# First attention in 24-row matmuls on four row groups, row maxima head by head with their mask, and the order of the steps and of the constants' matmuls anew

## The chip, the cores and the metric

The kernel runs on all 8 cores of one Trainium2 chip. Each core has four of the 32 sequences of 256 tokens and 128 channels, and no core speaks to another. The metric is the device time of the slowest core, in microseconds. A core has TensorE (matmuls, called PE in the profile, its weight loads PEld), VectorE (DVE), ScalarE (ACT), GpSimd (POOL) and SyncE (SP, which issues the loads and stores).

## What is computed

Four blocks follow each other, each with a residual: routed experts (`x + 0.5 * moe(norm(x))`), a windowed attention, the experts again, a gated network, a second attention with tanh in place of softmax, and the gated network again. The change is in the first attention, whose reference is:

```python
Q = (x @ Wq.T).reshape(B, S, HKV, G, HEAD_DIM)      # 4 groups of 4 heads, 8 channels a head
K = (x @ Wk.T).reshape(B, S, HKV, HEAD_DIM)
V = (x @ Wv.T).reshape(B, S, HKV, HEAD_DIM)
# every query sees the keys at most 128 positions away: K_win, V_win, valid
scores = jnp.einsum('bskgd,bswkd->bskgw', Q, K_win) * scale
scores = jnp.where(valid[None, :, None, None, :], scores, -jnp.inf)
attn = jax.nn.softmax(scores, axis=-1)
out = jnp.einsum('bskgw,bswkd->bskgd', attn, V_win).reshape(B, S, HQ * HEAD_DIM)
return out @ Wo.T
```

The expert block scores each token for 8 experts (three-layer router), gives it to the best two with 40 places each, and sums the experts' outputs by their weights.

## The kernel before

The four sequences of a core are four streams. `ROUND_STEPS` lists the steps of one stream. `schedule()` merges the four lists by the digits of `MERGE` (a digit is the stream whose next step is emitted; 4 is the preparation of weights). It has three strings: up to the first experts, from there to the second experts, and the rest. Every engine walks the same merged list and takes of each step the part that is its own, in order, so a step that waits holds up all that stands behind it on that engine. `bank_plan` gives each step its PSUM banks, from a ring of six that is used in turn; `wait_free` waits until the banks' last user has been read, `wait_full` for the matmuls, `wait_read` for the reader.

A head has 8 channels. For accuracy each query and key is split into a high and a low part, which makes 24 rows a head, kept in a part of 32 partitions (`PART`, `USED`); a 25th row holds the negated row maximum, so that scores come out with it subtracted. `stack_t` (helper L531) brings queries and keys onto the partitions as `qT` and `kT`. `kT` has four copies of the keys, each with three of its four parts zero (the clearing is L1309, the four copies L1157), so that a full 128-row matmul gives one group's scores.

`row_max` (L737, L744; 8 steps a stream) takes scores of 128 queries for four heads: two matmuls of 512 columns, and two of 256 columns that add -1e30 (`far_low`, `far_high`) to keys that are too far. VectorE reduces the 128x1024 scores to four maxima in one operation (L1566). After all eight, `stack_t` runs again with the maxima in it.

`window` (9 steps a stream) is one unit a step: scores of 128 keys for four heads, four matmuls of 256 columns (L759) and the two masks (L767), ScalarE's exponential over 128x1024 into one of two probability buffers a stream (L1091), and two units later (`SKEW`) the values, four f32 matmuls on 32 columns each (L781, two records a matmul). The ninth step takes the last two units' values. ScalarE copies out two sums a stream as 128x512 (L948); `context_t` transposes them in eight pieces and VectorE divides (L1589, L1593). The second attention's `resonance` steps (L911 scores, L924 values) have 24-row matmuls on row groups of 32 partitions already, two of them side by side.

In the expert block, `combine` (L692) multiplies the tokens' shares by the experts' outputs over 320 places in chunks of 128, 128 and 64 rows. `stay_awake` (L539) emits matmuls of constants, 41 in all, before a few steps; their results are overwritten. `down` (L846) is the gated network's last matmul, 128 rows throughout.

## Time and profile before

| what | us |
|---|---|
| median of 3 runs (357.07 to 393.91) | 357.72 |
| the profiled execution | 356.38 |
| its span on the slowest core, 6 | 354.3 |
| the spans of the other cores | 347.8 to 354.2 |

The span reaches from the first to the last instruction; the rest of the execution lies around it. The page gives for each engine the time in which it was busy. Durations of matmuls overlap in the pipeline, so what one costs is read from start to start. Times in the timeline are microseconds from the span's start.

### The profile page before, as it was taken

What the parts mean: (1) busy time and instruction counts of PE and PEld (TensorE: products, weight loads), DVE (VectorE), ACT (ScalarE), POOL (GpSimd) and SP (SyncE); (2) the same over time, 40 slices, a digit from 0 to 9 for tenths busy, and PEclk for the clock granted to TensorE, in tenths of its full rate; (3) what the DMA queues carried; (4) which work ended last, traced back from release to release, by engine and by line L of the source; (5) the groups of instructions that cost most, each with busy time, mean ns of one, the idle gap of its engine ahead of it and who ended that gap; (6) DMA issues with size and microseconds to landing.
All of it is one profiled execution on the core that took longest, in us unless ns stands there. A gap on an engine that the chain in (4) does not pass through costs nothing.

```text
span 354.3 us, 7037 instructions; the slowest of 8 cores (347.8 to 354.3 us)
## 1 busy us (share of the span) xinstructions
PE 328.5 (93%) x2649; PEld 260.3 (73%) x2649; DVE 211.9 (60%) x633; ACT 184.1 (52%) x399; POOL 74.2 (21%) x162
## 2 busy tenths in 40 slices
PE   2699999999889999999999999899979999999996
PEld 1499878987566557666699986897968686556585
DVE  2675488358878776403485569535887941344585
ACT  2446423262693355677764522244234569999721
POOL 5110215003500000000100104501156553602000
PEclk9989999999999999999999999999989959999999
DMA  7980000000000000000000000000000000000001
GB/s 174 324 302 25 3 1 2 2 1 0 2 0 2 0 3 0 2 2 2 0 3 0 2 2 0 2 2 2 0 2 0 1 2 2 0 3 2 2 15 45
DMA packets 3216, 8.24 MB, mean 23 GB/s; under 512 B 240, under 2 KB 2416, under 8 KB 2800
## 3 DMA queue, kind: packets, MB, share of 16 engines
q1 hardware_dynamic: 3184, 7.81, 7.1%
q8 instruction: 21, 0.34, 0.4%
q14 instruction: 11, 0.09, 0.1%
HBM read 7.28 MB, written 0.52 MB: 22 GB/s over the span
## 4 chain that ended last, share of the span: by engine, by line
PE 68%; DVE 12%; ACT 10%; issue 4%; DMA 3%; POOL 2%; SPq 0%; DVEq 0%; ACTq 0%; POOLq 0%
PE psum L551 6%; PE psum L552 6%; PE psum L554 6%; PE psum L666 5%; PE psum L781 5%; PE psum L759 5%; PE psum L692 4%; PE psum L531 4%; PE psum L523 4%; PE psum L737 3%; PE psum L654 3%; DMA x<-x_dram 3%; PE psum L846 2%; ACT hid L1091 2%; PE psum L767 2%
## 5 line engine op out<-in xcount | busy, mean ns | idle before, releaser
L1233 POOL TENSOR_TENSOR rstd<-var_eps,minus_half 128x2 f32<-128x2 f32 (+1 forms) x24 | 19.2, 801 | 182.5 <-DVE var_eps L1345 182.2
L1566 DVE TENSOR_REDUCE big_r<-psum 128x4 fp32r<-128x1024 f32 x32 | 37.9, 1221 | 14.3 <-PE psum L744 14.3
L551 PE MATMUL psum<-big_r,rW_halves 128*128 128x256 f32 x128 | 37.6, 294 | 3.3 <-DVE big_r L1387 3.3
L552 PE MATMUL psum<-big_r,rW_halves 128*128 128x256 f32 x128 | 36.4, 285 | 0.0
L554 PE MATMUL psum<-big_r,rW_halves 128*128 128x256 f32 x128 | 36.3, 284 | 0.0
L551 PEld LDWEIGHTS psum<-big_r,rW_halves 128*128 128x128 f32 x128 | 24.6, 192 | 3.9 <-DVE rW_halves L1402 3.1
L737 PE MATMUL psum<-kT_r,qT_r 128*128 128x512 f32 x64 | 22.8, 438 | 3.0 <-ACT kT_r L1157 1.0
L554 PEld LDWEIGHTS psum<-big_r,rW_halves 128*128 128x128 f32 x128 | 24.7, 193 | 0.0
L552 PEld LDWEIGHTS psum<-big_r,rW_halves 128*128 128x128 f32 x128 | 24.7, 193 | 0.0
L759 PE MATMUL psum<-qT_r,kT_r 128*128 128x256 f32 x128 | 23.0, 302 | 0.0
L1091 ACT ACTIVATE hid<-psum 128x1024 f32<-128x1024 f32 x16 | 16.4, 1024 | 12.7 <-PE psum L781 11.4
L1040 ACT ACTIVATE hid<-psum,w_small 128x160 f32<-128x160 f32 x32 | 10.0, 394 | 23.6 <-PE psum L654 23.6
L1364 DVE TENSOR_SCALAR xn<-x,mean_var,rstd 128x128 f32<-128x128 f32 x48 | 17.2, 446 | 6.8 <-POOL rstd L1233 6.6
L531 PEld LDWEIGHTS psum<-ident_r,big_r 128*128 128x128 f32 x136 | 17.8, 208 | 4.5 <-DVE value_pads L1655 2.1
L666 PE MATMUL psum<-hid,w_expert 128*128 128x160 f32 x128 | 19.5, 300 | 1.4 <-DVE hid L1509 1.4
L531 PE MATMUL psum<-ident_r,big_r 128*128 128x128 f32 x136 | 19.4, 296 | 1.4 <-DVE value_pads L1655 1.1
L1006 ACT ACTIVATE hid<-psum,w_small 128x256 f32<-128x256 f32 x16 | 7.6, 473 | 24.6 <-PE psum L554 24.4
L654 PE MATMUL psum<-kT,w_expert 128*128 128x160 f32 x128 | 19.4, 299 | 0.0
L666 PEld LDWEIGHTS psum<-hid,w_expert 128*128 128x128 f32 x128 | 18.0, 190 | 1.9 <-issue 1.3
L759 PEld LDWEIGHTS psum<-qT_r,kT_r 128*128 128x128 f32 x128 | 17.2, 190 | 2.8 <-issue 2.5
L523 PE MATMUL psum<-ident,xn 128*128 128x128 f32 x48 | 11.3, 316 | 8.6 <-DVE xn L1364 8.5
L654 PEld LDWEIGHTS psum<-kT,w_expert 128*128 128x128 f32 x128 | 18.0, 190 | 0.4 <-issue 0.4
(213 smaller groups left out, 825.2 us busy)
## 6 DMA issues: line engine op xcount, KB each, us to landing
w_expert<-w_expert_dram SPq DMA_DIRECT2D x2, 2048.0 KB, 19.0
kT<-w_router_dram SPq DMA_DIRECT2D x1, 1024.0 KB, 7.8
qT<-w_quantised_dram SPq DMA_DIRECT2D x1, 576.0 KB, 23.1
w_dense<-w_dense_dram SPq DMA_DIRECT2D x1, 544.0 KB, 22.3
x<-x_dram SPq DMA_DIRECT2D x4, 128.0 KB, 9.5
out_dram<-x SPq DMA_DIRECT2D x4, 128.0 KB, 2.0
kT<-w_router_dram SPq DMA_DIRECT2D x1, 256.0 KB, 4.4
w_small<-w_small_dram SPq DMA_DIRECT2D x1, 105.5 KB, 4.6
```

Source lines behind the costliest of these rows:

```text
L523: last = pe.transpose(cols(step, s, n, i, t * P, (t + 1) * P), src(t), ident[:, :])
L531: last = pe.matmul(cols(step, s, n, i, t * P, (t + 1) * P), src(t), ident_r[:, :], start=(t == 0), stop=True, skip_group_check=True)
L551: pe.matmul(o, weights[0], high, start=start, stop=False)
L552: pe.matmul(o, weights[1], high, start=False, stop=False)
L554: return pe.matmul(o, weights[0], low, start=False, stop=stop)
L654: last = pe.matmul(expert_hidden(s, n, i, c), W["eW1"][:, i, c * P:(c + 1) * P], slotT[:, i, :, :].rearrange("p b c -> p (b c)"), start=Tr ...
L666: last = pe.matmul(cols("experts", s, n, e // EG, e % EG * SLOT4, (e % EG + 1) * SLOT4), W["eW2"][:, e, c, :], hh[:, e, c, :], start=(c == ...
L737: pe.matmul(cols("row_max", s, n, 0, g // 2 * PSF, (g // 2 + 1) * PSF), qT[s][:, m, t * P:(t + 1) * P], kT[s][:, g:g + 2, b * SEQ:(b + 1) ...
L759: pe.matmul(cols("window", s, n, 0, g * SEQ, (g + 1) * SEQ), kT[s][:, g, b * SEQ + k * P:b * SEQ + (k + 1) * P], qT[s][:, j, b * SEQ:(b + ...
L1091: act.activation(probs_of(step, s, n), cols(step, s, n, 0, 0, 2 * PSF).rearrange("p (g q) -> p g q", g=4), func, scale=scale, bias=bias).t ...
L1233: pool.tensor_tensor(rstd[s][:, 0:rows, :], var_eps[s][:, 0:rows, :], minus_half[:, 0:rows, :], ALU.pow) \
L1566: dve.tensor_reduce(qs[s][:, t, 4 * m:4 * m + 4, USED:USED + 1], cols("row_max", s, n, 0, 0, 2 * PSF).rearrange("p (g k) -> p g k", g=KV), ...
```

## The change

On TensorE, `row_max` and the scores of `window` become four matmuls each, of 24 or 25 rows and 256 columns, on row groups of 32 partitions, two groups in a step (`heads_of_part`); keys are kept once. The mask matmuls go. The maxima's mask is added on VectorE, in the operation that takes the maximum, one a head (four of 128x256 a step, written back in place to PSUM). The windows' mask becomes a select on GpSimd over the exponentials (4 x 128 elements a partition), which zeroes those too far, and the values wait for it. The four groups of a unit lie in four column parts of one sum, so the sums are half as wide and `context_t` has four transposes and one division.

`attention` is shared by both attentions; a step whose predecessor on TensorE ended with values takes its own values first (`values_go_first`). Chunks of places become three of 128 rows, the third overlapping the second, with zeros in the repeated outputs (`REPEATED`); `share_t`, `slots` and `combine` use them whole. `begin` replaces `stay_awake`: it waits for the banks, emits constants' matmuls by a list with 31 of them, and the step's other waits come behind it. `MERGE` is another order. The x of all streams is loaded ahead of the second router's weights. Some constants are made during the first `choose` on GpSimd and no longer at the start. The rows of `Wo` are permuted on the host to the new order of heads.

```diff
-CHUNKS = [(c, min(P, SLOTS - c)) for c in range(0, SLOTS, P)]
+CHUNKS = [min(c, SLOTS - P) for c in range(0, SLOTS, P)]
+REPEATED = len(CHUNKS) * P - SLOTS
...
 
 MERGE = (
-    ("0040144001210321020132113134222201200312103203323213321300133123"),
-    ("044100013124013302232103102300021002300210110202201012022032011021302023233212132332110102313123"
-     "3212122032031231303103121301203103332021231023210331203321301322310013131310123"),
-    ("020020123021120210202023032130231301330201020001223212031220230000121202101112113021321013323031"
-     "1331310312133313233230231313"),
+    ("0024012424042030122130012312130213122102330113031320030312113332"),
+    ("410020410322041033213020310030100230201202001022222002030123012121023212123021231013123131231331"
+     "0020321321332103312031201311220130123331113130201201132120333230332011320310332"),
+    ("021002201201202012023023031230231303310210021000222120313020302200122010221110113212302111333023"
+     "1133103331131323133130132323"),
 )
...
+
+IDLE_MATMULS = {
+    ("logits_sum", 3, 0): 1, ("prefix", 3, 0): 3, ("experts", 0, 0): 3, ("combine", 0, 0): 3,
+    ("qkv", 0, 0): 2, ("stack_t", 0, 0): 3, ("norm_t", 2, 1): 1, ("logits_sum", 3, 1): 1, ("prefix", 3, 1): 3,
+    ("experts", 0, 1): 2, ("norm_t", 0, 3): 2, ("norm_t", 2, 3): 1, ("combine", 3, 1): 2, ("norm_t2", 0, 0): 1,
+    ("stack1_t", 0, 0): 3,
+}
 
...
+def heads_of_part(n):
+    half, pair = n // 2, n % 2
+    return [(2 * gg + jj, 2 * pair + gg, 2 * half + jj) for jj in range(2) for gg in range(2)]
...
+def values_go_first(steps):
+    first, in_columns = set(), False
     for step, s, n in steps:
-        if step == "experts":
-            at[(step, s, n)] = IDLE_MATMULS[step]
-            for one in ("prefix", "dispatch"):
-                at[last[one]] = IDLE_MATMULS[one]
-        elif step in ("router2", "stack1_t") and step not in last:
-            at[(step, s, n)] = IDLE_MATMULS[step]
-        last[step] = (step, s, n)
-    return at
+        if step in ("window", "resonance"):
+            if SKEW <= n < UNITS:
+                if in_columns:
+                    first.add((step, s, n))
+                in_columns = not in_columns
+            else:
+                in_columns = n == UNITS
+        elif step in ON_TENSOR:
+            in_columns = False
+    return first
 def units_of_part(n, skew):
...
+                    load_x(one)
                 load("router2")
-                load_x(1)
-                for one in range(2, STREAMS):
-                    load_x(one)
                 for pack in ("expert1", "expert2", "dense", "quantised"):
...
+                def begin(step, s, n, i):
+                    wait_free(pe, step, s, n, i)
+                    first = E // EG if step == "experts" else 0
+                    for _ in range(IDLE_MATMULS.get((step, s, n), 0) if i == first else 0):
+                        pe.matmul(cols(step, s, n, i, 0, PSF), ident_b[:, :],
+                                  ones_b[:, None, :].to_broadcast([P, PSF // P, P]), start=True, stop=True,
+                                  skip_group_check=True)
...
                 def row_max(s, n):
+                    t, heads = n // 4, heads_of_part(n % 4)
+                    begin("row_max", s, n, 0)
                     if n == 0:
                         for j in range(3):
                             wait_read(pe, "stack_t", s, 0, j)
-                        pe.wait_ge(k_zero[s], 1)
-                    t, m = n // 4, n % 4
-                    b, k = t // TS, t % TS
-                    wait_free(pe, "row_max", s, n, 0)
-                    for g in range(0, KV, 2):
-                        pe.matmul(cols("row_max", s, n, 0, g // 2 * PSF, (g // 2 + 1) * PSF),
-                                  qT[s][:, m, t * P:(t + 1) * P], kT[s][:, g:g + 2, b * SEQ:(b + 1) * SEQ],
-                                  start=True, stop=False, skip_group_check=True)
-                    for half in range(2):
-                        o = cols("row_max", s, n, 0, half * PSF, (half + 1) * PSF) \
-                            .rearrange("p (g k) -> p g k", g=2)[:, :, (1 - k) * P:(2 - k) * P]
-                        far = (far_low if k == 0 else far_high)[:, None, :].to_broadcast([P, 2, P])
-                        last = pe.matmul(o, ident_b[:, :], far, start=False, stop=True,
-                                         skip_group_check=True)
+                    for at, g, m in heads:
+                        rows = slice(g * PART, g * PART + USED)
+                        last = pe.matmul(cols("row_max", s, n, 0, at * SEQ, (at + 1) * SEQ),
+                                         qT[s][rows, m, t * P:(t + 1) * P], kT[s][rows, 0, 0:SEQ],
+                                         start=True, stop=True)
                     last.then_inc(full("row_max", s, n, 0), 1)
+                def window_scores(s, n):
+                    k, heads = n % 2, heads_of_part(n // 2)
+                    begin("window", s, n, 0)
+                    if n == 0:
+                        for i in range(2):
+                            wait_read(pe, "stack_t", s, 1, i)
+                    for at, g, j in heads:
+                        rows = slice(g * PART, g * PART + USED + 1)
+                        last = pe.matmul(cols("window", s, n, 0, at * SEQ, (at + 1) * SEQ),
+                                         kT[s][rows, 0, k * P:(k + 1) * P], qT[s][rows, j, 0:SEQ],
+                                         start=True, stop=True)
+                    last.then_inc(full("window", s, n, 0), 1)
+                def window_values(s, u):
+                    k, heads = u % 2, heads_of_part(u // 2)
+                    sums = ("window", s, u - u % 4, 1)
+                    if u % 4 == 0:
+                        begin(*sums)
+                    pe.wait_ge(probs_masked[s], u + 1)
+                    pr = probs_of("window", s, u)
+                    for at, g, j in heads:
+                        vv = v0[s][:, k, g % 2, g // 2:g // 2 + 2, :].rearrange("p b d -> p (b d)")
+                        last = pe.matmul(cols(*sums, 0, SEQ)[at * PART:(at + 1) * PART, :], vv, pr[:, at, :],
+                                         start=(u % 4 == 0), stop=(u % 4 == 3), skip_group_check=True)
+                    last.then_inc(full(*sums) if u % 4 == 3 else probs_used[s], 1)
+                def attention(step, s, n, scores, values):
+                    if n < SKEW:
+                        scores(s, n)
+                    elif n == UNITS:
+                        for u in range(UNITS - SKEW, UNITS):
+                            values(s, u)
+                    elif (step, s, n) in VALUES_FIRST:
+                        values(s, n - SKEW)
+                        scores(s, n)
+                    else:
+                        scores(s, n)
+                        values(s, n - SKEW)
...
-                            copy_out(step, s, u - 3, 1, ctxT[s][:, u // 4, :], 0, PSF)
+                            copy_out(step, s, u - 3, 1, ctxT[s][:, u // 4, :], 0, SEQ)
...
-                        act.wait_ge(k_zero[s], 1)
-                        wait_full(act, "stack_t", s, n, 2)
-                        for g in range(KV):
-                            rows = slice(g * PART, (g + 1) * PART)
-                            last = act.activation(kT[s][rows, g, :], cols("stack_t", s, n, 2, 0, TOK)[rows, :], ACT.Copy)
-                        last.then_inc(read("stack_t", s, n, 2), 1)
+                        copy_out("stack_t", s, n, 2, kT[s][:, 0, :], 0, TOK)
...
+                    if (s, n) == (0, 0):
+                        chained(pool.memset(too_far, 0.0))
+                        for t, step in ((0, -1), (1, 1)):
+                            other = too_far[:, t, (1 - t) * P:(2 - t) * P]
+                            const(pool.affine_select(out=other, in_=other, compare_op=ALU.is_ge, fill=MASKED,
+                                                     base=0, pattern=[[step, P]], channel_multiplier=-step))
+                    if n == 0:
+                        const(pool.memset(eo[s][0:REPEATED, :, len(CHUNKS) - 1, :], 0.0))
+                        chained(pool.memset(v0[s][:, :, :, :, :], 0.0))
+                        for t in range(NT):
+                            const(pool.memset(v0[s][:, t, :, 0:3:2, HD:HD + 1], 1.0))
...
-                    pool.memset(kT[s][:, :, :].bitcast(F32), 0.0).then_inc(k_zero[s], 1)
+                def window(s, n):
+                    if n == UNITS:
+                        return
+                    k = n % 2
+                    step = 2 * k - 1
+                    other = probs_of("window", s, n)[:, :, (1 - k) * P:(2 - k) * P]
+                    wait_read(pool, "window", s, n, 0)
+                    pool.affine_select(out=other, in_=other, compare_op=ALU.is_ge, fill=0.0, base=0,
+                                       pattern=[[0, KV], [step, P]], channel_multiplier=-step) \
+                        .then_inc(probs_masked[s], 1)
...
-                    t, m = n // 4, n % 4
+                    t, heads = n // 4, heads_of_part(n % 4)
+                    dve.wait_ge(consts_done, CONSTS + LATER_CONSTS)
                     wait_full(dve, "row_max", s, n, 0)
-                    dve.tensor_reduce(qs[s][:, t, 4 * m:4 * m + 4, USED:USED + 1],
-                                      cols("row_max", s, n, 0, 0, 2 * PSF).rearrange("p (g k) -> p g k", g=KV),
-                                      AX.X, ALU.max, negate=True).then_inc(read("row_max", s, n, 0), 1)
+                    for at, g, m in heads:
+                        ps = cols("row_max", s, n, 0, at * SEQ, (at + 1) * SEQ)
+                        last = dve.tensor_tensor_reduce(ps, ps, too_far[:, t, :], -1.0, HIGHEST, ALU.add, ALU.min,
+                                                        qs[s][:, t, 4 * m + g, USED:USED + 1])
+                    last.then_inc(read("row_max", s, n, 0), 1)
                 def sums(step, s, n):
```

## Rows read from the trace of the kernel before

**Rows 1.** The page, busy time of each engine, its share and instructions.

```profile
PE 328.5 (93%) x2649; PEld 260.3 (73%) x2649; DVE 211.9 (60%) x633; ACT 184.1 (52%) x399; POOL 74.2 (21%) x162
```

**Rows 2.** Stages: window, length, busy time (instructions) by engine, granted clock, DMA share, GB/s.

```profile
77.70:93.80 16.10, 14.93 (x88) 11.55 (x88) 12.18 (x45) 8.28 (x31) 7.47 (x20) 1.00 0.00 1
93.80:149.10 55.30, 52.69 (x394) 33.79 (x394) 40.24 (x47) 29.64 (x55) 0.61 (x1) 1.00 0.00 1
149.10:182.00 32.90, 32.90 (x329) 22.61 (x329) 10.74 (x41) 25.92 (x41) 1.45 (x2) 1.00 0.01 2
...
290.00:340.00 50.00, 48.14 (x502) 30.35 (x501) 20.68 (x62) 42.51 (x64) 12.99 (x38) 0.96 0.01 1
```

**Rows 3.** Groups of instructions: busy us, mean ns of one, idle before.

```profile
L1566 DVE TENSOR_REDUCE big_r<-psum 128x4 fp32r<-128x1024 f32 x32 | 37.9, 1221 | 14.3 <-PE psum L744 14.3
```

**Rows 4.** Timeline, TensorE, maxima and a window step: start, us, what.

```profile
113.06 0.71 PE L737 MATMUL psum<-kT_r,qT_r 128*128 128x512 f32 x2
...
113.76 0.71 PE L737 MATMUL psum<-kT_r,qT_r 128*128 128x512 f32 x2
...
114.46 0.72 PE L759 MATMUL psum<-qT_r,kT_r 128*128 128x256 f32 x4
...
115.35 0.64 PE L781 MATMUL psum<-probs,v 128*32 128x256 f32 x8
...
115.92 0.73 PE L737 MATMUL psum<-kT_r,qT_r 128*128 128x512 f32 x2
```

**Rows 5.** Timeline, TensorE, second attention.

```profile
322.26 0.75 PE L911 MATMUL psum<-qT_r,kT_r 24*128 24x256 f32 x8 [0.16 <-issue]
...
322.94 0.64 PE L924 MATMUL psum<-probs,value_pads 128*32 128x256 f32 x8
...
323.51 0.50 PE L911 MATMUL psum<-qT_r,kT_r 24*128 24x256 f32 x4
...
323.94 0.64 PE L924 MATMUL psum<-hid,value_pads 128*32 128x256 f32 x8
...
325.40 0.64 PE L924 MATMUL psum<-shareT,value_pads 128*32 128x256 f32 x8
...
325.86 0.61 PE L924 MATMUL psum<-probs,value_pads 128*32 128x256 f32 x8
```

**Rows 6.** VectorE: two rows of the timeline, two groups.

```profile
15.19 0.48 DVE L1382 TENSOR_SCALAR big<-psum,w_small 128x256 f32<-128x256 f32 x1
15.59 0.47 DVE L1382 TENSOR_SCALAR big_r<-psum,w_small 128x256 fp32r<-128x256 f32 x1
...
L1610 DVE TENSOR_TENSOR big<-hid,psum 128x256 f32<-128x256 f32 x24 | 10.1, 421 | 0.8
...
L1454 DVE MATCH_VALUE_LOAD top_at<-top,small 128x8 f32 x16 | 1.3, 82 | 0.3
```

**Rows 7.** ScalarE, groups and two operations of tiles (ns min/median/max).

```profile
L1091 ACT ACTIVATE hid<-psum 128x1024 f32<-128x1024 f32 x16 | 16.4, 1024 | 12.7 <-PE psum L781 11.4 <-PE psum L767 1.3
...
L948 ACT ACTIVATE big<-psum x8: 590/592/650, 125.0 to 179.3; 128x512 f32<-128x512 f32 x8
...
L948 ACT ACTIVATE xnT<-psum x8: 376/383/385, 83.4 to 292.9; 128x256 f32<-128x256 f32 x8
```

**Rows 8.** Timeline, GpSimd, a select at the start.

```profile
3.05 0.29 POOL L1216 TENSOR_SCALAR_AFFINE_SELECT far_low<-far_low 128x128 bf16<-128x128 bf16 x1
```

**Rows 9.** The chain that ended last: start, us, what.

```profile
77.77 4.27 PE psum L692 x24
...
340.66 2.90 PE psum L846 x24
```

**Rows 10.** Timeline, TensorE at the start.

```profile
10.22 2.55 PE L539 MATMUL psum<-ones_b,ident_b 128*128 128x512 bf16 x10
...
15.42 0.36 PE L551 MATMUL psum<-big_r,rW_halves 128*128 128x256 f32 x1 [2.64 <-DVE big_r L1387]
```

**Rows 11.** A stretch as in rows 2.

```profile
284.00:288.00 4.00, 4.00 (x20) 4.00 (x21) 2.33 (x6) 2.05 (x3) 2.75 (x6) 0.50 0.02 4
```

316 lines of the change are left out of this document (134 added, 182 removed).

## The prediction

> **What bounds the kernel now.** I read the page first. TensorE is busy for 328.5 of 354.3 us [rows 1], so at first sight any matmul removed is time won. Busy time alone doesn't say that, so I cut the span into stages by the first and last row maximum and by the last exponential of the first attention [rows 2]. The reader is to see four of them. From 77.7 to 93.8 the combines end and the attention is prepared. From 93.8 to 149.1 the 32 row maxima are taken: TensorE is busy for 52.7 of 55.3 us, but VectorE for 40.2, and 37.9 of those are the row maxima alone [rows 3], whose engine waited for TensorE for 14.3 us. From 149.1 to 182 TensorE has no idle time at all, while ScalarE is busy for 25.9 of 32.9. From 290 to 340, in the second attention, TensorE has 48.1 and ScalarE 42.5 of 50. So TensorE is the bound, and in each attention stage another engine stands close behind it: VectorE with the maxima, ScalarE with the exponentials.
>
> Then I read the timeline for start-to-start times, since durations of pipelined matmuls overlap. One row maximum costs TensorE 0.70 us (113.06 to 113.76). One window step is scores with masks 0.89 and values 0.57, together 1.46 us (114.46, 115.35, 115.92) [rows 4]. A step that has scores and masks alone streams the columns of a row maximum, so I give it 0.70 too. The second attention already has the form that the first is given: four 24-row score matmuls take 0.43 us when values follow (323.51 to 323.94); eight take 0.68 (322.26 to 322.94), so four that are followed by more of their kind take 0.25; values take 0.57 when scores follow (322.94 to 323.51) and 0.46 when values follow (325.40 to 325.86) [rows 5].
>
> **The change, part by part.** *Scores and masks on TensorE.* A row maximum falls from 0.70 to 0.25 or 0.43, I take 0.27. A window step falls from 1.46 to 0.43 + 0.57 = 1.00. Two score steps and two value steps in the order scores, values, values, scores cost about 0.3 less than in alternation (0.43 + 0.46 + 0.57 + 0.25 = 1.71 against 2.00). By the new order string five such pairs arise in the first attention and nine in the second. Scores and masks followed by values take 0.89, the same columns followed by a full-array matmul 0.70 [rows 4]. The Trainium skill, "TensorEngine Tiling (Array Packing)", Key Properties, says that a change of tiling mode drains the array; by that rule the 0.19 between them is the cost of a switch, the trace agrees, and the sum would be the same, since the 0.3 comes from rows that hold their switches.
>
> *Row maxima on VectorE.* One reduction of 128x1024 (1.22 us alone, 37.9 / 32 = 1.18 each in the union [rows 3]) becomes four operations of 128x256, each with one PSUM and one SBUF input, an output in PSUM and a result accumulated into one element. No row shows this operation. Lower bound: a 128x256 operation with two inputs lasts 0.42, and its start-to-start is about 0.08 less than it lasts, as the pair at 15.19 and 15.59 shows for one that lasts 0.48 (start-to-start 0.40) [rows 6]; so 0.34 a head, 1.36 in all. Upper bound: 0.42 without overlap and the 0.08 of the small state instruction beside FIND_INDEX8 [rows 6] for reading out the accumulator: 0.50, or 2.0 in all. I take 0.40 a head, 1.6 in all, the start-to-start of the nearest PSUM row. So VectorE gets 32 x 0.42 = 13 us more work, where it had 14.3 us idle.
>
> From 93.8 to 149.1 this decides. VectorE after: 32 x 1.6 = 51.2, plus what else it does there (40.2 - 37.9 = 2.3, and about 1.0 for the heads' split of one more stream that the new order puts into it), 54.5 us. TensorE after: 52.7 - 32 x 0.43 = 38.9; the windows in this stretch change from 15 scores and 12 values (12 x 1.46 + 3 x 0.70 = 19.6) to 19 and 17 (17 x 1.00 + 2 x 0.25 = 17.5), and one context gives back 0.4: 36.4. So VectorE sets this stretch, and it takes 54.5 for 55.3: **-0.8**. What TensorE saves there is idle time, except that four scores and five values more have been done by its end. The Trainium skill, "TensorEngine Tiling (Array Packing)", PSUM Bottleneck, warns of this: tiling makes TensorE faster and not the emptying of PSUM. By that rule the maxima's gain on TensorE is worth nothing, which is the sum's answer as well; the rows before carry it.
>
> *From the last row maximum to the end of the windows.* Left are 13 scores and 15 values where there were 17 and 20. TensorE: 17 x 1.46 + 3 x 0.43 = 26.1 before; after, 13 x 1.00 + 2 x 0.43 - 5 x 0.3 = 12.4. Three contexts with four transposes instead of eight give 1.3 (0.1 each). 32.9 becomes 17.9. But ScalarE has 25.9 - 4 x 1.02 = 21.8 left, less 1.3 since six copies of context are half as wide (0.59 to 0.38 each) [rows 7]: 20.5. It ends the stretch, and the mask on GpSimd adds one pass at the end of the chain. A 128x128 select took 0.29 [rows 8]; the new one has 512 elements a partition, so between 0.29 and four times that, 1.18. I take 0.8, nearer the upper end since the elements are four times as many. 21.3 us: **-11.6**. The 32 selects (26 us) are otherwise covered, as GpSimd is busy for 0.6 and 1.5 us in these two stretches [rows 2]; each of them stands two steps ahead of its values, and if that cover is gone, values wait on TensorE with all that is queued behind them.
>
> *Combines.* Every third matmul has 64 rows now and gets 128, padded with zeros. 24 records took 4.27 us in the combine and 2.90 in down, whose matmuls are the same 128x128 f32 without a short one [rows 9]. Of 96 records half lie in each block: 48 x (0.178 - 0.121) = **-2.7** before the attention, where TensorE has 1.2 idle of 16.1, and -2.7 again after 241.
>
> *Start.* TensorE fills 10.22 to 15.42 with constants' matmuls and idleness [rows 10] while the second router's weights come. The new order puts a second stream's router there (12 matmuls, 1.4 us at full clock) and loads x of three streams first, 384 KB, which delays those weights. Gain between 0 and 3; I take **-1.0**.
>
> *Last block.* -2.7 from combines; nine pairs x 0.3 = 2.7, of which I count half, 1.4, since ScalarE is close [rows 2]; the constants' matmuls fall from 41 to 31 and stand where TensorE waits, 0.3. Together **-4.4**.
>
> At nothing I cost the four copies of keys that become one (ScalarE, covered by VectorE in the same stretch), the memset of keys that goes, and the constants that move behind the first choice: GpSimd has room there. The smaller copy and division of contexts are in the sums or covered. No wait is added to SP's queue apart from the order of loads.
>
> Sum: 1.0 + 2.7 + 0.8 + 11.6 + 4.4 = 20.5. The profiled execution took 356.4 us (span 354.3), so 335.9; the median of the runs shown, 357.7, lies 1.3 above it, and I predict 337 us.
>
> **Rivals.** *Cheap heads.* If a head costs 0.34, the stretch of maxima takes 32 x 1.36 + 3.3 = 46.8 (-8.5); with TensorE's whole saving later (-15.0) and in the last block (-5.7) the time is 325. For it: operations overlap at their ends [rows 6]. Against: ScalarE's 20.5 us don't shrink. Chance 0.25.
>
> *The clock falls.* TensorE would be idle for a third of the stretch of maxima. In 284 to 288 the granted clock was 0.50, the 1.2 GHz level, though its matmuls filled the time [rows 11]. If it stays low from first to last maximum, 36.4 becomes 72.8, 18.3 more than VectorE's 54.5, and the time is 355. Against: the same core kept 1.00 from 77.7 to 93.8 with gaps [rows 2]. Chance 0.10.
>
> *The masks' chain.* With two probability buffers a stream's cycle of two units is exponential 1.02 [rows 7], select up to 1.18, values 0.57 and hand-overs. Where one stream runs alone TensorE waits some 0.5 us a step; over 13 steps that is 6.5 us and the time is 344. For it: TensorE takes values in order. Against: two streams mostly alternate. Chance 0.10.
>
> *Slower: the head's operation runs at half rate.* If reading and writing PSUM at once takes two cycles an element, a head costs 256 elements more at the reduction's 1.19 ns each (1221 / 1024 [rows 3]), 0.40 + 0.30 = 0.70, and the maxima 128 x 0.30 = 38 us: 375. It is no gain from 0.56 a head on (20.5 / 128 more than 0.40) and decides for slower by 2% from 0.62. Against it: with one SBUF and one PSUM input the multiply at L1610 takes 0.42 [rows 6]; but its output is in SBUF. The Trainium skill, "Vector Engine (DVE) Microarchitecture Reference", Points that are easy to get wrong, says that two SBUF sources which are not bf16 halve the rate of such forms; here one source is in PSUM, so by the rule the time would not be halved, and no row shows it. Chance 0.08.
>
> **How the numbers follow.** Forecast 0.47 (own range 329 to 346), cheap heads 0.25, clock 0.10, chain 0.10, half rate 0.08. Range 318 to 352: down past 325 by the 3 us of the start and ScalarE's copies, up past the chain and most of the upper bound for a head (2.0 in all gives 12.8 more, 350). It leaves out the half rate, the full clock case and little else. About 2% (7 us) is what a measurement can tell from no change. Faster: all of the first two but 0.01, 0.09 of the chain, 0.02 of the clock: 0.82. Slower: 0.07 of half rate. Same: 0.11.
>
> **What would show it.** Right: VectorE nearly without gaps from the first to the last maximum and at 1.6 us each; TensorE at 0.43 + 0.57 a window step; the stretch behind it near 21 us with ScalarE full; combines at 0.12 a record. Wrong: heads far from 0.40, TensorE waiting for GpSimd's selects, granted clock below 1.00 amid the maxima, or a router block that grew by what the attention gave.

## The result, and the profile after

The changed kernel takes 366.16 us (median of 4 runs, 365.09 to 366.84), the kernel before took 358.26 on the same chip: a ratio of 1.023, interval 1.019 to 1.027. It is slower, by 1.9 to 2.7%, so it stays open whether by more than 2%; 337 us was forecast. Any kernel has now and then an execution in a slower state, as one of 393.91 us among the four of the kernel before, and ratios here leave these out, while medians and ranges take in all. The page of the slowest core, busy time and the rows of tenths:

```profile
PE 330.3 (91%) x2559; PEld 261.3 (72%) x2559; DVE 223.5 (61%) x845; ACT 181.2 (50%) x387; POOL 90.8 (25%) x197
...
PE   0599998999799799998999999899998899999996
...
PEclk9969998999955555658559999999999968999999
```

TensorE shows 90 matmuls fewer (2559 for 2649 [rows 1]) and is busy for 1.8 us longer. The last row says why: in the slices from 100 to 190 us, the time of the maxima and the windows, the clock granted to it reads 5 or 6 tenths but for one slice, near 0.50, the 1.2 GHz level. Before it read 9 in all of them. All eight cores show it:

```profile
core 0: 361.1 us, clock 0.868
...
core 5: 358.0 us, clock 0.886
...
core 7: 364.5 us, clock 0.860
```

before, the cores had 0.976 to 0.995. The windows view, core 7 (columns as in [rows 2]: busy time of each engine and its instructions, then the granted clock, the DMA share and GB/s):

```profile
96.00:100.00 4.00, 2.09 (x16) 1.25 (x14) 4.00 (x23) 1.37 (x8) 0.41 (x4) 0.94 0.02 4
100.00:145.00 45.00, 40.72 (x242) 28.40 (x242) 33.72 (x174) 19.64 (x37) 6.35 (x10) 0.50 0.00 1
...
165.00:170.00 5.00, 4.39 (x44) 2.85 (x44) 2.69 (x13) 3.56 (x5) 1.27 (x2) 1.00 0.00 0
170.00:190.00 20.00, 19.67 (x139) 10.40 (x140) 4.19 (x17) 12.44 (x17) 8.35 (x13) 0.53 0.01 2
195.00:220.00 25.00, 25.00 (x226) 24.09 (x225) 15.11 (x47) 12.20 (x32) 2.00 (x3) 1.00 0.01 2
```

From 96 to 100 TensorE is busy for half of the time, as VectorE holds it up; then the clock is at 0.50, and from 195 on, in the routers, at 1.00 again. Before, 93.8 to 182 stood at 1.00 throughout [rows 2]. At the lower clock the attention's own matmuls cost (timeline of TensorE):

```profile
126.39 0.79 PE L772 MATMUL psum<-qT_r,kT_r 25*128 25x256 f32 x4 [0.74 <-DVE big_r L1600]
127.11 1.08 PE L787 MATMUL psum<-hid,v 128*32 128x256 f32 x8
127.97 1.08 PE L787 MATMUL psum<-probs,v 128*32 128x256 f32 x8
```

Scores take 0.72 from start to start when values follow, and values 0.86 when values follow, where the second attention before had 0.43 and 0.46 [rows 5].

The groups that answer to [rows 3] and [rows 8], VectorE's from first to last maximum, GpSimd's of the whole span:

```profile
L1600 DVE CUSTOM_DVE_ANT_0 psum<-psum,kT 128x256 f32<-128x256 f32 x128 | 50.0, 462 | 17.1 <-PE psum L758 17.0
L1600 DVE DVE_READ_ACCUMULATOR2_ANT big_r<- 128x1 fp32r x128 | 18.5, 144 | 0.0
...
L1339 POOL TENSOR_SCALAR_AFFINE_SELECT hid<-hid 128x512 f32<-128x512 f32 x16 | 10.2, 634 | 23.2 <-ACT hid L1115 23.2
```

VectorE waited 17.0 us for TensorE in the stretch in which it was to have no gap.

The stages are told below by five marks: the first matmul of the first experts, TensorE's first row maximum, the end of the last maximum on VectorE, the end of the last exponential of the first attention, and the first matmul of the second experts. Each is a time in a timeline. Core 5 of the kernel before is the one that had nearly the full clock (0.995), so it stands beside core 6, the slowest.

| stage, us | before, core 6 | before, core 5 | after, core 7 |
|---|---|---|---|
| to the first experts | 55.9 | 53.6 | 61.0 |
| to the first row maximum | 36.0 | 36.0 | 33.7 |
| maxima | 57.2 | 57.2 | 72.1 |
| to the last exponential | 27.9 | 27.9 | 23.7 |
| to the second experts | 41.9 | 41.9 | 42.5 |
| to the end | 135.4 | 131.2 | 131.5 |
| span | 354.3 | 347.8 | 364.5 |

### The profile page after: what moved, and what is told of

Its sections match the earlier page's. It is cut to its first block, busy times and chain, and to the rows that moved or that the text cites. A ratio compares the mean times of both kernels' runs of the same rounds, so it can differ in the third digit from the quotient of the medians.

```text
span 364.5 us, 7144 instructions; the slowest of 8 cores (358.0 to 364.5 us)
## 1 busy us (share of the span) xinstructions
PE 330.3 (91%) x2559; PEld 261.3 (72%) x2559; DVE 223.5 (61%) x845; ACT 181.2 (50%) x387; POOL 90.8 (25%) x197
## 4 chain that ended last, share of the span: by engine, by line
PE 66%; DVE 16%; ACT 7%; issue 4%; POOL 3%; DMA 3%; SPq 1%; DVEq 0%; ACTq 0%; POOLq 0%
PE psum L787 7%; PE psum L559 6%; PE psum L571 6%; PE psum L572 6%; PE psum L574 6%; PE psum L687 5%; PE psum L675 4%; PE psum L772 4%; PE psum L944 4%; DVE psum L1600 3%; PE psum L758 3%; PE psum L930 3%; DMA kT<-w_router_dram 3%; PE psum L551 2%; PE psum L714 2%
## 5 line engine op out<-in xcount | busy, mean ns | idle before, releaser
L1600 DVE CUSTOM_DVE_ANT_0 psum<-psum,kT 128x256 f32<-128x256 f32 x128 | 50.0, 462 | 17.1 <-PE psum L758 17.0
L559 PEld LDWEIGHTS psum<-ident_r,big_r 128*128 128x128 f32 x136 | 23.4, 262 | 3.4 <-issue 2.9
L559 PE MATMUL psum<-ident_r,big_r 128*128 128x128 f32 x136 | 25.2, 352 | 0.5 <-DVE big_r L1681 0.4
L571 PEld LDWEIGHTS psum<-big_r,rW_halves 128*128 128x128 f32 x128 | 25.2, 197 | 0.4 <-issue 0.4
L758 PE MATMUL psum<-kT_r,qT_r 24*128 24x256 f32 x128 | 22.5, 454 | 3.1 <-DVE big_r L1600 2.9
L572 PEld LDWEIGHTS psum<-big_r,rW_halves 128*128 128x128 f32 x128 | 25.1, 196 | 0.0
L574 PEld LDWEIGHTS psum<-big_r,rW_halves 128*128 128x128 f32 x128 | 25.0, 195 | 0.0
L758 PEld LDWEIGHTS psum<-kT_r,qT_r 24*128 24x128 f32 x128 | 14.6, 279 | 14.5 <-issue 7.0
L1396 DVE TENSOR_SCALAR xn<-x,mean_var,rstd 128x128 f32<-128x128 f32 x48 | 15.2, 363 | 15.8 <-POOL rstd L1244 15.8
L772 PE MATMUL psum<-qT_r,kT_r 25*128 25x256 f32 x128 | 20.5, 434 | 3.1 <-DVE big_r L1600 2.0
L772 PEld LDWEIGHTS psum<-qT_r,kT_r 25*128 25x128 f32 x128 | 14.3, 284 | 11.2 <-issue 6.7
## 6 DMA issues: line engine op xcount, KB each, us to landing
w_expert<-w_expert_dram SPq DMA_DIRECT2D x2, 2048.0 KB, 18.8
```

The lines of the kernel that those rows point to most:

```text
L559: last = pe.matmul(cols(step, s, n, i, t * P, (t + 1) * P), src(t), ident_r[:, :], start=(t == 0), stop=True, skip_group_check=True)
L571: pe.matmul(o, weights[0], high, start=start, stop=False)
L572: pe.matmul(o, weights[1], high, start=False, stop=False)
L574: return pe.matmul(o, weights[0], low, start=False, stop=stop)
L758: last = pe.matmul(cols("row_max", s, n, 0, at * SEQ, (at + 1) * SEQ), qT[s][rows, m, t * P:(t + 1) * P], kT[s][rows, 0, 0:SEQ], start=Tru ...
L772: last = pe.matmul(cols("window", s, n, 0, at * SEQ, (at + 1) * SEQ), kT[s][rows, 0, k * P:(k + 1) * P], qT[s][rows, j, 0:SEQ], start=True ...
```

## Experiments

Two theories were set against each other first. *Gaps*: VectorE's longer work in the maxima makes TensorE wait, and the waits bring the clock down. *Narrow*: TensorE's clock falls, or stays down, because its matmuls use 24 or 25 rows and no longer the whole array. The rival to both was that the time is VectorE's own, whatever the clock.

**No gaps: constants' matmuls ahead of every step of the attention.**

```diff
+IDLE_MATMULS.update({("row_max", s, n): 1 for s in range(STREAMS) for n in range(8)})
+IDLE_MATMULS.update({("window", s, n): 1 for s in range(STREAMS) for n in range(UNITS)})
```

> The changed kernel with one constants' matmul of 512 columns over the whole array ahead of every row maximum and every window step (64 more, 0.21 us each at full clock, 13.4 us of TensorE). In the changed kernel the granted clock is 0.5 from 100 to 190 us. Clock theory (the low clock is what costs the time): the clock stays near 1.0, the stretch of maxima falls from 71 to about 55 us (VectorE's 32 x 1.53 + 3), the windows behind it from 24 to about 21, and the time from 366 to about 347. Vector theory (the chain of VectorE sets the stretch, whatever the clock): the maxima stay at 70 us, and the time is 366 to 370. If the clock does not rise although the array is used more, the time grows by twice 13 us, to about 390.

394.36 us (384.88 to 402.46). Windows of the slowest core, and of core 5:

```profile
95.00:100.00 5.00, 3.69 (x23) 2.23 (x21) 4.92 (x28) 2.14 (x12) 0.00 (x0) 0.96 0.00 0
100.00:205.00 105.00, 105.00 (x511) 54.69 (x511) 49.70 (x246) 36.74 (x54) 15.92 (x25) 0.50 0.00 1
...
100.00:205.00 105.00, 104.07 (x692) 57.97 (x692) 57.56 (x272) 51.58 (x87) 21.76 (x34) 0.72 0.00 1
```

On the slowest core TensorE had no idle time at all for 105 us, and the clock was at 0.50 for all of it. So it stays down without waits. Whether they start the fall is not told by this, since this run too had a wait ahead of it. The full-width constants between the narrow matmuls didn't lift it there. On the others it came back earlier: core 5 was low for 61 of these us, and between 85 and 215 us the cores were low for 55 to 109 us, where the kernel after had 82 to 96.

The Trainium skill, "TensorE: Matmul & The Clock Gate", What's actually happening, says that the clock is given by how busy TensorE has been. By that rule this run should have ended the low clock; the trace of the slowest core differs, with 105.00 us busy of 105.00 at 0.50, and the measurement decides: being busy was not enough here.

**VectorE's work as before, TensorE's as after**: one reduction of 128x1024 a step, with the mask of the maxima left out.

```diff
-                    for at, g, m in heads:
-                        ps = cols("row_max", s, n, 0, at * SEQ, (at + 1) * SEQ)
-                        last = dve.tensor_tensor_reduce(ps, ps, too_far[:, t, :], -1.0, HIGHEST, ALU.add, ALU.min,
-                                                        qs[s][:, t, 4 * m + g, USED:USED + 1])
+                    dve.tensor_reduce(..., cols("row_max", s, n, 0, 0, 2 * PSF).rearrange("p (g m k) -> p g m k", g=2, m=2),
+                                      AX.X, ALU.max, negate=True).then_inc(read("row_max", s, n, 0), 1)
```

> The changed kernel with one reduction of 128x1024 a step in place of the four heads' operations; the maxima's mask is left out. VectorE's work a step falls from 1.53 to about 1.18 us, so TensorE is hardly held up any more. Gaps theory (the clock fell because TensorE waited for VectorE): the clock stays near 1.0 and the maxima take about 45 us; time about 335. Narrow theory (24-row matmuls and values on 32 columns do not hold the clock, gaps or not): the clock falls as before to 0.5 amid the maxima, TensorE's half-rate work sets the stretch, 60 to 70 us; time 355 to 366.

355.81 us (354.46 and 357.16), with the clock still low, on the slowest core for some 70 us and on the eight cores for 38 to 75; the slowest core, maxima and windows:

```profile
93.50:157.00 63.50, 58.16 (x428) 37.21 (x428) 41.65 (x49) 32.40 (x60) 13.23 (x28) 0.65 0.00 1
157.00:183.50 26.50, 26.42 (x178) 15.29 (x175) 5.04 (x20) 15.98 (x20) 8.99 (x14) 0.50 0.01 2
```

Here VectorE waits (busy 41.65 of 63.50), TensorE has little idle time, and the clock is at half for 44 of the 63.5 us (which makes a mean of 0.65) and then for all 26.5. So it falls and stays low without VectorE's longer work. The time is 10 us below the 366 of the kernel after; as the clock was low for less time too, that is no price of VectorE's work alone.

**The other way round**: the kernel before, with every reduction done twice.

```diff
+                    dve.tensor_reduce(rden[s][:, t, m, :, None],
+                                      cols("row_max", s, n, 0, 0, 2 * PSF).rearrange("p (g k) -> p g k", g=KV),
+                                      AX.X, ALU.max, negate=True)
```

> The kernel before, with every reduction of the row maxima done twice (the first into a scratch tile), so VectorE has some 2.35 us a step against 0.70 of TensorE with whole-array matmuls. The stretch of maxima takes about 32 x 2.35 = 75 us for 55 before, so the time is near 378 by either theory. Gaps theory: with TensorE waiting a third of that time the granted clock falls to 0.5 there. Narrow theory: whole-array matmuls hold it at 1.0 in spite of the gaps.

386.74 us, one run, where 378 was expected. The first 68 of the 87 us of maxima on the slowest core, and the clock of the whole span:

```profile
92.00:160.00 68.00, 51.29 (x286) 30.47 (x286) 61.19 (x66) 24.04 (x54) 2.79 (x9) 0.85 0.00 1
```

```profile
PEclk9989999999866889999999999999996985999999
```

TensorE idles for a quarter of 68 us. The clock dips amid that, for 3 to 14 us at a time and 17 to 24 in all on the eight cores, and comes back while the gaps go on. So gaps alone lower it too, but with whole-array scores it doesn't stay low.

**The start alone put back**: first order string, order of loads and constants' matmuls up to the first experts.

```diff
                 load("small")
+                load("router2")
                 for one in range(1, STREAMS):
                     load_x(one)
-                load("router2")
```

> The changed kernel with the start of the kernel before: its first order string, its order of loads (the second router's weights ahead of the other three x) and its constants' matmuls up to the first experts. In the changed kernel the first experts begin 5.1 us later than before. If that is the work of order and loads, this gives back 4 to 5 us: about 361. If it comes from the constants made later on GpSimd or the waits placed behind the banks, under 1 us: 365 to 366.

363.68 us, ratio to before 1.018 (1.013 to 1.024). On core 5 the first experts begin at 53.6, where the kernel after had 58.7 on that core. Of these 5.1 us the time got 2.5, half of what was expected: the median of all cores' spans fell by 3.8, from 361.9 to 358.1, and the slowest core sat at a clock of 0.854, where the kernel after had 0.860.

**Whole-array scores in the kernel after.** The same four matmuls of 256 columns, now over 128 rows, in the maxima and the windows. A score is then a sum over four heads, so the kernel doesn't compute the reference; ScalarE scales its exponent by a quarter.

```diff
-                        rows = slice(g * PART, g * PART + USED)
+                        rows = slice(0, P)
...
-                        rows = slice(g * PART, g * PART + USED + 1)
+                        rows = slice(0, P)
```

> The kernel after, with the score matmuls of both the maxima and the windows contracting over all 128 rows instead of 24 or 25 (same four matmuls of 256 columns in each step, same order, same vector and GpSimd work; the scores are then sums over four heads and the output is not the reference's, and the exponent is scaled by a quarter). Narrow theory (the clock falls at the waits of 96 to 100 us, and 24-row matmuls do not bring it back where whole-array ones do, as in the kernel before with doubled reductions): the granted clock is back at 1.00 within some 5 to 15 us after the fall, the stretch of maxima lasts 55 to 58 us for 71.3, the windows 21 for 23.8, and the time is 346 to 350 us for 366. Rival (the waits for VectorE keep it low, whatever the rows): the low stretch stays 70 to 95 us long and the time is 364 to 370.

359.69 us (352.6 to 361.7, 9 runs). Cores had 0.938 to 0.990 for 0.860 to 0.886. Core 7 kept nearly the whole clock and had a span of 345.7. Its maxima and windows, and what VectorE waited for in the maxima (us in total, times, longest):

```profile
93.00:158.00 65.00, 54.57 (x432) 40.62 (x432) 54.10 (x274) 32.49 (x61) 13.23 (x28) 0.97 0.00 1
158.00:176.00 18.00, 17.25 (x178) 12.19 (x177) 5.91 (x23) 15.23 (x21) 9.02 (x15) 1.00 0.01 2
```

```profile
DVE psum L1600 <- PE psum L758: 10.3, 14, 1.6
```

The order, the columns and VectorE's work are those of the kernel after, whose clock stayed low for 82 to 96 us; here it was low for 3 to 17 us up to the second experts, with TensorE idle for 10.4 of 65 us. So the form of the score matmuls decides whether it stays down. That form is two things, the 24 or 25 rows and the row groups, and no run took them apart; the scores' values differ as well, and the last experiment speaks against these as the cause. VectorE's work is no rival any more: it is the same, and the maxima took 64.8 us for 72.1. The expected 346 to 350 was missed for the slowest core: five cores lie within 345.7 to 350.6. Of the three others two had a low stretch of 31 us in the second attention, which has narrow matmuls in every kernel; the other six had 3 to 10 us there. And the maxima took 64.8 us, not 55 to 58: VectorE did its 54.1 us of work, which is the forecast's 54.5, but waited 10.3 for TensorE, as is taken up below.

**The windows alone made whole**, with the same change of what is computed.

```diff
-                        rows = slice(g * PART, g * PART + USED + 1)
+                        rows = slice(0, P)
```

> The kernel after with only the window scores contracting over all 128 rows (sums over four heads, so the output is not the reference's; exponent scaled by a quarter); the row maxima stay in 24-row matmuls. Windows are interleaved with the maxima from the first stream on. If the narrow maxima alone let the clock fall and the whole-array windows bring it back: low for 15 to 40 us in place of 75, time 358 to 363. If the two together are needed to lift it: low as in the kernel after, 364 to 368. If either one is enough to keep it up: low for under 15 us, 350 to 360 as with both.

362.69 us (360.94 to 365.11), ratio to before 1.015 (1.007 to 1.022). The slowest core:

```profile
93.10:165.20 72.10, 66.17 (x432) 45.32 (x432) 54.43 (x273) 32.71 (x61) 13.28 (x28) 0.69 0.00 1
165.20:183.20 18.00, 17.25 (x179) 12.15 (x177) 5.84 (x23) 15.24 (x21) 9.02 (x14) 1.00 0.01 2
```

The maxima last as long as in the kernel after, the windows 18.0 for 23.7. The clock comes back at 145 to 148 us, before the last maximum, and falls again on five cores, for 3 to 17 us. It is low for 44 to 68 us (15 to 40 expected), against 82 to 96 with both parts narrow and 3 to 17 with neither. Both narrow parts have a share, the maxima the larger.

**One part of the change in the kernel before: the maxima's scores in 24 rows**, masks still on TensorE and one reduction a step.

```diff
-                    for g in range(0, KV, 2):
-                        pe.matmul(cols("row_max", s, n, 0, g // 2 * PSF, (g // 2 + 1) * PSF),
-                                  qT[s][:, m, t * P:(t + 1) * P], kT[s][:, g:g + 2, b * SEQ:(b + 1) * SEQ],
+                    for jj in range(2):
+                        for gg in range(2):
+                            at, g, mm = 2 * gg + jj, 2 * (m % 2) + gg, 2 * (m // 2) + jj
+                            rows = slice(g * PART, g * PART + USED)
+                            pe.matmul(cols("row_max", s, n, 0, at * SEQ, (at + 1) * SEQ),
+                                      qT[s][rows, mm, t * P:(t + 1) * P], kT[s][rows, g, b * SEQ:(b + 1) * SEQ],
```

> The kernel before, with the two whole-array matmuls of each row maximum turned into four 24-row matmuls on two row groups (heads paired as in the kernel after), masks still added on TensorE, one reduction a step. VectorE has the same work, so TensorE has hardly a wait (it was busy 52.7 of the 55.3 us of maxima). Theory that narrow matmuls alone bring the clock down: it falls to 0.50 amid the maxima, TensorE's 52.7 us of work there cost up to twice, and the time is 370 to 400. Theory that it takes both a wait of TensorE to fall and narrow matmuls to stay down: the clock stays at 1.00, a step costs TensorE the same or up to 0.2 less, and the time is 354 to 359.

364.45 us, ratio 1.017 (1.009 to 1.025), between the two expectations. Cores, and on the slowest one the last 4.5 us before the fall and the stretch of maxima:

```profile
core 0: 360.4 us, clock 0.938
...
core 3: 352.5 us, clock 0.976
```

```profile
95.00:99.50 4.50, 4.05 (x32) 3.28 (x32) 4.25 (x8) 3.58 (x13) 0.00 (x0) 1.00 0.00 0
...
90.10:154.40 64.30, 63.09 (x467) 41.54 (x468) 41.29 (x51) 31.09 (x63) 2.30 (x7) 0.81 0.00 1
```

TensorE is busy for 63.1 of 64.3 us, and for 4.05 of 4.50 ahead of the fall at 99.5, and yet the clock fell on all cores, for 10 to 24 us. The kernel before, with the same work on VectorE, has waits too and kept 1.00 through them (core 6):

```profile
102.50:107.50 5.00, 3.42 (x21) 2.09 (x20) 2.45 (x2) 3.92 (x11) 0.00 (x0) 1.00 0.00 0
```

Where the clock fell least (0.976) the span is 352.5, no longer than the kernel before at that clock (354.2). So these narrow maxima cost only through the clock, and VectorE's longer work isn't needed for it to fall. But it came back within 24 us, so narrow maxima with masks behind them don't keep it down as the changed kernel does.

**The windows' scores in 25 rows in the kernel before**, masks still on TensorE.

```diff
-                            for g in range(KV):
+                            for at in (0, 2, 1, 3):
+                                g = 2 * (j % 2) + at // 2
+                                rows = slice(g * PART, g * PART + USED + 1)
```

> The kernel before, with the window scores as 25-row matmuls on two row groups (four of 256 columns as before; two heads of each step are computed twice in place of the other two, so the output is not the reference's), masks still on TensorE. Narrow alone: clock falls to 0.50 in 149 to 182 us, time 365 to 385. Both needed: clock stays at 1.00; four scores on two row groups may take less than the 0.43 to 0.45 us of whole-array ones, at most 0.2 us a step over 32 steps, so 350 to 358.

357.69 us, ratio 0.999 (0.996 to 1.003). Maxima and windows of the slowest core:

```profile
91.70:149.10 57.40, 54.70 (x405) 31.06 (x406) 41.15 (x52) 31.24 (x63) 2.51 (x8) 1.00 0.00 1
149.10:176.90 27.80, 27.80 (x281) 15.02 (x279) 6.82 (x30) 20.94 (x28) 1.45 (x2) 1.00 0.00 1
```

This kernel computes two heads of a step twice and leaves out the other two. The clock stays, and the stages last what they lasted: four narrow scores with masks behind them save nothing. Of what the windows gained, most comes from the masks leaving TensorE and about 1 us from the row groups (16.9 us against 18.0 in the first and the last of the versions at the end, at full clock).

**The padded combines alone, in the kernel before.**

```diff
-CHUNKS = [(c, min(P, SLOTS - c)) for c in range(0, SLOTS, P)]
+CHUNKS = [min(c, SLOTS - P) for c in range(0, SLOTS, P)]
...
-                                             shareT[s][0:m, i, t * P:(t + 1) * P], eo[s][0:m, t // TS, i, :],
+                                             shareT[s][:, i, t * P:(t + 1) * P], eo[s][:, t // TS, i, :],
```

> The kernel before with the combine matmuls of 64 rows padded to 128 (overlapping last chunk, repeated rows zeroed), nothing else. Each of 96 combine matmuls 0.121 us for 0.178: -2.7 us in each of the two blocks, so 5.4 less than the kernel before, 351 to 353, with the clock as before. Rival (in the kernel before the mix of shapes costs nothing on the path, or the second block's share is hidden): 354 to 358.

356.07 us, ratio 0.993 (0.989 to 0.998): by the ratio -2.4 us, not -5.4. Each 12 combines take 1.50 us for 2.08, as priced, and this is what follows (TensorE, core 5):

```profile
82.58 1.50 PE L694 MATMUL psum<-eo,shareT 128*128 128x128 f32 x12
83.92 0.38 PE L524 MATMUL psum<-ident,xn 128*128 128x128 f32 x2
...
85.79 1.54 PE L532 MATMUL psum<-ident_r,big_r 128*128 128x128 f32 x10 [1.49 <-issue]
```

The transposes that stood at 85.77 in the kernel before start at 83.92; then TensorE waits 1.49 us. VectorE's last split of the heads, which these stacks read, ends at 85.7 here and at 86.1 there. Its first row maximum comes 0.4 us earlier, at 89.24 for 89.61. The gain went into waiting for VectorE. On four cores, this one among them, the wait is followed by a short low clock, which the kernel before does not have there, and the maxima last 57.5 to 57.6 us for 57.1:

```profile
86.70:90.10 3.40, 3.30 (x12) 2.39 (x11) 2.42 (x7) 3.34 (x12) 3.00 (x9) 0.50 0.00 0
```

**A version that keeps what helps**, the first mixture. The kernel after with the maxima of the kernel before and its start; narrow windows, GpSimd's masks, padded combines, values first and the new order stay.

```diff
-                    for at, g, m in heads:
-                        rows = slice(g * PART, g * PART + USED)
-                        last = pe.matmul(... qT[s][rows, m, t * P:(t + 1) * P], kT[s][rows, 0, 0:SEQ], start=True, stop=True)
+                    for g in range(0, KV, 2):
+                        pe.matmul(... qT[s][:, m, t * P:(t + 1) * P], kT[s][:, g:g + 2, 0:SEQ], start=True, stop=False, ...)
+                    for half in range(2):
+                        ...
+                        first, second = (ident_b, far_low) if t == 0 else (far_low, ident_b)
+                        last = pe.matmul(o, first[:, :], second[:, None, :].to_broadcast([P, 2, P]), start=False, stop=True, ...)
```

> A mixture: the kernel after with the row maxima of the kernel before (whole-array matmuls of 512 columns against zero-padded keys, masks added on TensorE, one reduction a step) and the start of the kernel before (first order string, load order, constants up to the first experts); the 25-row windows, GpSimd's masks, padded combines and values-first order stay. Theory that the 24-row row maxima let the clock fall, and that the narrow windows only keep it down once it is: the clock stays near 1.00 through maxima and windows as in the kernel before, maxima 55 to 57 us, windows 18 to 23 us for 32.9, first experts at 54 to 56 us, and the time is 338 to 344. Rival (25-row windows with the masks off TensorE bring the clock down by themselves): 0.50 for over 25 us between the last maximum and the second experts, time 350 to 358.

350.17 us (347.9 to 350.94), ratio 0.976 (0.969 to 0.982): faster than both kernels, and 6 us above the 338 to 344 expected. Maxima and windows on a core that kept the clock and on one that didn't (core 5, then core 4):

```profile
91.00:151.80 60.80, 56.38 (x431) 32.12 (x432) 41.08 (x47) 35.45 (x70) 15.21 (x28) 1.00 0.01 1
151.80:168.70 16.90, 15.41 (x179) 9.36 (x177) 6.43 (x23) 14.73 (x21) 8.93 (x14) 1.00 0.01 2
```

```profile
90.90:155.30 64.40, 60.53 (x431) 34.38 (x432) 41.34 (x47) 35.48 (x70) 15.19 (x28) 0.92 0.00 1
155.30:179.30 24.00, 23.44 (x174) 12.99 (x172) 5.06 (x21) 15.59 (x20) 9.01 (x14) 0.58 0.01 1
```

Three cores of eight dropped to half in the windows, where TensorE was busy for 23.4 of 24.0 us, and lost 7 us by it. Ahead of the fall, from 155.3 to 159.2, it was busy for 3.36 of 3.90. With the masks off TensorE, the clock can fall in 25-row windows without narrow maxima.

**The same with all three order strings of the kernel before.**

```diff
-    ("410020410322041033213020310030100230201202001022222002030123012121023212123021231013123131231331"
+    ("044100013124013302232103102300021002300210110202201012022032011021302023233212132332110102313123"
...
```

> The mixture above with all three order strings of the kernel before. If the new order gives nothing once the clock stays: within 2 us of the mixture, 338 to 345. If the new order of the steps is worth something there (it was searched for other step costs): 345 to 352. If narrow windows alone bring the clock down: 350 to 358.

359.04 us (357.26 to 361.55), ratio 1.003 (0.998 to 1.007), above all that was expected (338 to 358). Its core 4 had a clock of 0.995 and a span of 341.3, but four cores stood at 0.929 to 0.938 and 356.6 to 359.4. On core 1 the clock was low for 34 us as the second attention began:

```profile
286.00:292.00 6.00, 6.00 (x36) 4.54 (x34) 0.30 (x1) 4.39 (x8) 0.55 (x3) 0.50 0.01 3
292.00:322.00 30.00, 29.87 (x244) 17.33 (x244) 7.82 (x22) 21.72 (x32) 9.08 (x29) 0.65 0.01 1
322.00:326.00 4.00, 3.93 (x43) 2.77 (x41) 2.70 (x8) 4.00 (x6) 1.69 (x4) 1.00 0.00 0
```

So the order is worth some 3 us at full clock (341.1 against 338.5, the shortest spans of each), and some 9 in the time, by how long the clock stays low. Four cores were low for 34 us in the second attention, which is narrow in every kernel, and the others for 0 to 17; what makes the difference, no run shows.

**Windows over the whole array too**, in the version above, whose keys are zero-padded already.

```diff
-                        rows = slice(g * PART, g * PART + USED + 1)
+                        rows = slice(0, P)
```

> The mixture of h_whole_max with its window scores contracting over all 128 rows too (the keys lie zero-padded there already, so the result is the same); nothing else. In h_whole_max three cores of eight showed 0.50 for 20.5 us right after the windows and five did not, and their spans were 345 to 349 against 340 to 342. Theory (narrow scores lower the clock): the 20.5 us pieces are gone, scores cost TensorE the same four times 256 columns, the spans of all cores lie at 338 to 343 and the time is 343 to 347 for 350. Rival (the falls behind the windows come from something else, context transposes or the second experts): 20.5 us pieces stay and the time is 349 to 352.

348.78 us (345.4 to 354.67), ratio 0.966 (0.957 to 0.975). In the profiled execution, one of the three at 345.4 to 345.5, the low stretches of the windows are gone. Two cores, and the windows of core 6:

```profile
core 2: 343.6 us, clock 0.980
...
core 6: 338.0 us, clock 0.995
```

```profile
150.37:168.35 17.98, 17.23 (x179) 12.21 (x178) 5.82 (x22) 15.23 (x21) 9.02 (x14) 1.00 0.01 2
```

All cores lie in 338.0 to 343.6 there, and none was low for over 3.4 us from 85 to 215 us. The three executions at 345.4 to 345.5 lie in the range expected. The other three took 352.0 to 354.7: one to three cores of each stood at 0.947 to 0.951, with spans of 350 to 353. Where their clock fell isn't known. The median is 1.4 below that of the version with narrow windows, less than the intervals can tell, so the theory rests on the one trace. This kernel leaves nothing out and still keeps the clock, which speaks against the summed scores as what kept it in the experiments above.

The time at a clock of 0.50 from 85 to 215 us, which holds the first attention, on the core with the least and the core with the most of it in each trace:

| kernel | low, us |
|---|---|
| before | 0 |
| before, windows narrow | 0 |
| before, combines padded | 0 to 3 |
| before, every reduction twice | 17 to 24 |
| before, maxima narrow | 10 to 24 |
| after | 82 to 96 |
| after, start as before | 79 to 89 |
| after, constants ahead of every step | 55 to 109 |
| after, one reduction | 38 to 75 |
| after, windows over the whole array | 44 to 68 |
| after, all scores over the whole array | 3 to 17 |
| old maxima and start, narrow windows | 0 to 31 |
| old maxima, start and order, narrow windows | 0 to 10 |
| old maxima and start, windows over the whole array | 0 to 3 |

## Why the prediction was wrong

The marks of three cores that kept at least 0.99 of the clock, beside the forecast's terms. "Whole scores" is the kernel after with whole-array scores, core 7; "best" is the last version, core 6.

| stage, us | before, core 5 | forecast | whole scores | best |
|---|---|---|---|---|
| to the first experts | 53.6 | -1.0 | 59.4 (+5.8) | 53.8 |
| to the first row maximum | 36.0 | -2.7 | 33.7 (-2.3) | 35.1 |
| maxima | 57.2 | -0.8 | 64.8 (+7.6) | 61.5 |
| to the last exponential | 27.9 | -11.6 | 18.0 (-9.9) | 17.9 |
| to the second experts | 41.9 | 0 | 41.3 (-0.6) | 41.4 |
| to the end | 131.2 | -4.4 | 128.5 (-2.7) | 128.3 |
| span | 347.8 | -20.5 | 345.7 (-2.1) | 338.0 |

**The clock.** The forecast left it at 1.00 and gave its fall 1 in 10, since "the same core kept 1.00 from 77.7 to 93.8 with gaps". Those gaps were 1.2 of 16.1 us, where a third of the maxima was to be idle, and they lay between whole-array matmuls. The step that failed is that a matmul in 24 rows on a row group was priced in time alone, with the clock left at 1.00. Core 7 of the kernel after took 364.5, the same kernel with whole-array scores 345.7 where the clock stayed: the difference of 18.8 us is about what the clock costs. It holds the second attention's short falls too, and whole-array scores take TensorE longer than narrow ones at the same clock (in the windows of the first mixture and the last version 17.2 us for 15.4), so it is a round size and no exact one. The rival of the falling clock had this right in part: its 72.8 us for the maxima came true (72.1). But it gave idleness as the cause, where the kernel stays low without it, and it ended the low clock at the last maximum, where the windows paid as well (23.7 for 18.0); it came to 355.

**The start.** Forecast -1.0, measured +5.1 both between the slowest cores (55.9 to 61.0) and between core 5 of each (53.6 to 58.7), and back to 53.6 with the old start in the kernel after. I had seen that the second router's weights would land later and counted as sure that a second stream's router would fill the time. That term had the wrong sign.

**The maxima.** The price of a head was right: 0.38 from start to start for 0.40 (97.26 and 97.64 in the timeline after), with 54.1 us of work on VectorE for 54.5. That VectorE would be "nearly without gaps" was wrong: 17.0 us of waits for TensorE in the kernel after, and 10.3 with whole-array scores at nearly full clock, where TensorE was busy for 54.6 us and not the forecast's 36.4. How many would be left with 24-row scores at full clock, no run shows. I added up each engine's work and took the larger sum as the stretch. TensorE's steps come in a fixed order, and between two row maxima it often has a window step or a router's work to do, for which VectorE waits. That this order makes the gaps is argued from the waits (14 of them, the longest 1.6 us), and not tested by itself. The sum of one engine bounds a stretch from below.

**The windows.** Forecast -11.6, measured -9.9 with whole-array scores and -11.0 with 25-row ones (16.9 us on core 5 of the first mixture), both at full clock. The size was near, the reason was not: ScalarE was to fill the stretch, and it was busy for 15.2 of 18.0 and 14.7 of 16.9, less than TensorE (17.2 and 15.4). A border was misread on the way: the last exponential of the kernel before ended at 177.0, not at 182, and the 5 us of ScalarE from there on belong to the routers. In the kernel after the gain was -4.2. The mask on GpSimd took 0.63 for my 0.8 and no rival of its chain came true.

**Combines** are 0.12 a record as priced, but a part of their gain is a wait for VectorE: alone they gave 2.4 us of 5.4. With the other changes around them the stage before the maxima gave 2.3 of 2.7. **The last block** gave 2.7 of 4.4 between cores of like clock.

Of the rivals, half rate was wrong in its reason (a head costs 0.38); that its 375 lies 9 us from the result, and the forecast 29, is luck.

## What to carry to other kernels

Read the row of the granted clock beside every stretch whose matmuls you mean to narrow, and price them at both levels. Here 25-row scores in place of whole-array ones saved nothing in one kernel and about 1 us of 18 in another, and with the maxima they cost the clock. Where the operand lies zero-padded anyway, contract over the whole array. And a stretch in which two engines take turns in a fixed order lasts longer than the busier of the two: look for what stands between two of the slower engine's inputs.

## What the hardware showed that was not expected

- TensorE without any idle time at 0.50 of its clock for 105 us on one core, with a constants' matmul of 512 columns and 128 rows in each step between the narrow ones. The kernel before had a small sign of it: on its slowest core the clock was low as the second attention's narrow matmuls began, and 1.00 behind that:

```profile
283.70:294.00 10.30, 10.15 (x50) 8.55 (x51) 3.57 (x10) 6.79 (x12) 4.27 (x9) 0.50 0.01 2
294.00:340.00 46.00, 44.14 (x480) 27.65 (x479) 20.68 (x62) 39.32 (x59) 12.44 (x35) 1.00 0.01 2
```

- The same kernel on eight cores gives spans that follow the clock: 340.1 us at 0.985 to 348.9 at 0.951 in one execution of the first mixture. Most of what separates cores of one run, and runs of one kernel, is how long a core's clock is low. Cores of like clock are alike to 2 or 3 us (those of the kernel before at 0.981: 350.7 to 353.3), so comparing them shows the effect of an edit of that size from a single profile.
- The operation that adds the mask and takes the maximum of 128x256 in PSUM lasts 0.46 us, starts every 0.38, and its separate reading of the accumulator (0.14) lies beside it. A select of 128x512 on GpSimd takes 0.63.

What stays open: whether the 24 or 25 rows or the row groups do it; why whole-array constants between narrow matmuls lifted the clock so much less than whole-array scores did; whether the masks' whole-array matmuls are what brings it back in the kernel before with narrow maxima; and whether the 32-column values matmuls have a share. No run took those apart. Nor does one show the clock falling from a TensorE without any wait: each fall of the first attention that was looked at has a short one ahead of it.
